# Context chunks held a layer ahead, feature units moved between quantizations, zero matmuls in the small layers

### Which function is being tuned?

```python
# L0_ffn: every activation is quantized by the absolute maximum of the whole tensor
def act_qdq(x):
    scale = max(max(abs(x)) / 32767, 1e-12)
    return clip(round(x / scale), -32768, 32767) * scale
x = act_qdq(x)
up, gate = act_qdq(x @ qdq(w_up).T), act_qdq(x @ qdq(w_gate).T)
gate = act_qdq(gate * u16(sigmoid(gate)))
out = act_qdq(gate * up) @ qdq(w_down).T

# L2_xattn: random features over the context; KV and Z need the context only, not x
rf_q = exp((Q / sqrt(d)) @ projection.T) / sqrt(m)
rf_k = exp((K / sqrt(d)) @ projection.T)
KV, Z = rf_k.T @ V, sum(rf_k)
out = (rf_q @ KV) / (rf_q @ Z + 1e-6)
```

### Which lines change?

`HeldChunk` gives the first chunk of L0_ffn and of L2_xattn, and the projection, buffers of their own, that live a layer longer; the loads are issued at the start of the layer before (L0_attn, and after the expert weights in L1_ffn), where `load_weights` of the projection is left out. In L0_ffn the feature units are placed anew among the absolute maxima. `keep_busy` puts n matmuls of zeros (bf16, 128 x 128 by 128 x 512, written to a PSUM bank that nothing reads then) into TensorE's program; 26 calls of 2 to 28 matmuls stand in the small layers. L0_ffn, L1_attn and L2_xattn get none.

```diff
+HELD_FOR = {"L0_attn": "L0_ffn", "L1_ffn": "L2_xattn"}

+    def keep_busy(self, pe, bank, n):
+        for _ in range(n):
+            pe.matmul(self.ps[:, bank, :], self.net.zeros_bf[:, 0:P], self.net.zeros_bf[:, :], start=True, stop=True,
+                      skip_group_check=True)
...
+class HeldChunk:
+    TILES, M = 7, 64
...
+    def load(self, sp):
...
+        sp.dma_start(self.projection[:, :, :].rearrange("p c m -> p (c m)"), self.net.ins["pack_L2_xattn"])\
+          .then_inc(self.loaded[0], 16)
+        sp.dma_start(self.ctxT[:, :, :], ctxT[:, :, m * n * P:(m + 1) * n * P]).then_inc(self.loaded[1], 16)
+        sp.dma_start(self.ctx[:, :, 0:D], ctx[:, m * n:(m + 1) * n, :]).then_inc(self.loaded[2], 16)
...
 # QuantizedGatedLayer (L0_ffn), tensor
         f.start(pe)
+        f.logits(pe, 0, 0, 4)
         self.absmax.tensor(pe, 0)
-        f.logits(pe, 0)
+        f.logits(pe, 0, 4)
         self.x_turned.tensor(pe, L["quantized"], 1)
...
         f.logits(pe, 1)
+        self.absmax.tensor(pe, 2)
         f.sums(pe, 0)
-        self.absmax.tensor(pe, 2)
-        f.logits(pe, 2)
         f.sums(pe, 1)
         self.absmax.tensor(pe, 3)
+        f.logits(pe, 2)
+        self.absmax.tensor(pe, 4)
         f.sums(pe, 2)
-        self.absmax.tensor(pe, 4)
...
 # SelfAttention (L0_attn, L2_attn), tensor
         self.scores(pe, 1)
+        L.keep_busy(pe, 7, 5)
...
             last.then_inc(L["pT_in_psum"], 1)
+            L.keep_busy(pe, 7 if u == 0 else 1, 4)
...
+        else:
+            L.keep_busy(pe, 1, 8)
         self.output(pe, self.units - 1)
+        if not meanwhile:
+            L.keep_busy(pe, 1, 2)
...
 # ExpertLayer (L1_ffn), tensor; L2_attn, L3_attn and L3_ffn begin likewise
+        L.keep_busy(pe, 0, 7)
         self.norm.tensor(pe)
+        L.keep_busy(pe, 0, 3)
         self.net.wait_weights(pe, L.name)
...
 # Float8Layer (L2_ffn), tensor
+        L.keep_busy(pe, 2, 4)
         self.norm.tensor(pe)
         for k in range(2):
             self.absmax.tensor(pe, k)
+            L.keep_busy(pe, 2, 16 - 4 * k)
...
             .then_inc(L["y_in_psum"], 1)
+        L.keep_busy(pe, 2, 8)
...
 # LinearAttention (L3_attn), tensor
+        L.keep_busy(pe, 4, 28)
         pe.wait_ge(L["attended"], 1)
...
             .then_inc(L["y_in_psum"], 1)
+        L.keep_busy(pe, 4, 10)
...
 # AdaptedExpertLayer (L3_ffn), tensor
             if e >= 2:
+                L.keep_busy(pe, 7, 3)
                 pe.wait_ge(L["adapted_ready"], e - 1)
...
+        L.keep_busy(pe, 7, 24)
         self.h_turned.tensor(pe, L["h_summed"], E + 1)
+        L.keep_busy(pe, 7, 2)
```

More of the change, by code:

```diff
@@ L163, in __init__ @@
         self.loaded = [nc.alloc_semaphore(f"{n}_weights_loaded") for n in LAYERS]
+        self.held = None
         self.first_loaded = nc.alloc_semaphore("x_and_consts_loaded")
@@ L1464, in sync @@
     def sync(self, sp):
+        self.net.held.load(sp)
         self.net.load_weights(sp, LAYERS.index(self.L.name) + 1)
@@ L1495, in tensor @@
         self.attended.tensor(pe, L["attended"], self.att.units)
+        L.keep_busy(pe, 0, 2)
         self.attended.wait(pe)
         project(pe, L.ps[:, 6, 0:D], self.oT, self.w("W_o", c=DC), slice(0, D)).then_inc(L["y_in_psum"], 1)
+        L.keep_busy(pe, 0, 4)
     def scalar(self, act):
@@ L1587, in tensor @@
         project(pe, L.ps[:, 6, 0:D], xnT, self.w("Wv", c=DC), slice(0, D)).then_inc(L["v_in_psum"], 1)
+        L.keep_busy(pe, 0, 5)
         pe.wait_ge(L["kT_ready"], DC)
@@ L1622, in vector, with __init__ @@
         o.after(dve.tensor_tensor(net.x[:, :], net.x[:, :], self.w("bout"), ALU.add))
+class HeldChunk:
+    TILES, M = 7, 64
+    def __init__(self, net, ctx, layer, first):
+        nc, self.net, self.layer, self.first = net.nc, net, layer, first
+        self.ctxT = ctx.enter_context(nc.sbuf_tensor(f"{layer}_held_ctxT", [P, DC, self.TILES * P], F32))
+        self.ctx = ctx.enter_context(nc.sbuf_tensor(f"{layer}_held_ctx", [P, self.TILES, D + 1], F32))
+        self.projection = ctx.enter_context(nc.sbuf_tensor(f"{layer}_held_projection", [P, DC, self.M], F32))
+        self.loaded = [nc.alloc_semaphore(f"{layer}_held_{n}_loaded") for n in ("projection", "ctxT", "ctx")]
+    def load(self, sp):
+        n, m = self.TILES, self.first
+        ctxT = self.net.ins["ctxT"].rearrange("(c p) t -> p c t", p=P)
+        ctx = self.net.ins["ctx"].rearrange("(j p) d -> p j d", p=P)
+        sp.dma_start(self.projection[:, :, :].rearrange("p c m -> p (c m)"), self.net.ins["pack_L2_xattn"])\
+          .then_inc(self.loaded[0], 16)
+        sp.dma_start(self.ctxT[:, :, :], ctxT[:, :, m * n * P:(m + 1) * n * P]).then_inc(self.loaded[1], 16)
+        sp.dma_start(self.ctx[:, :, 0:D], ctx[:, m * n:(m + 1) * n, :]).then_inc(self.loaded[2], 16)
 class FeatureSums:
@@ L1636, in __init__, with wait_loaded @@
         self.first, self.count = self.SHARES[L.name]
-        ring = min(self.RING, self.count)
-        self.ctxT = [L.sb(f"ctxT{c}", [P, DC, self.TILES * P]) for c in range(ring)]
-        self.ctx = [L.sb(f"ctx{c}", [P, self.TILES, D + 1]) for c in range(ring)]
+        self.held = L.net.held if L.net.held and L.net.held.layer == L.name else None
+        ring = range(1 if self.held else 0, min(self.RING, self.count))
+        self.ctxT = ([self.held.ctxT] if self.held else []) + [L.sb(f"ctxT{c}", [P, DC, self.TILES * P]) for c in ring]
+        self.ctx = ([self.held.ctx] if self.held else []) + [L.sb(f"ctx{c}", [P, self.TILES, D + 1]) for c in ring]
         self.rf = [L.sb(f"rf{c}", [P, self.TILES * self.M]) for c in range(2)]
[L1641 to L1644, removed]
+        self.projection = self.held.projection if self.held else L.sb("projection", [P, DC, self.M])
     def load_projection(self, sp):
+        if self.held:
+            return
         sp.dma_start(self.projection[:, :, :].rearrange("p c m -> p (c m)"), self.net.ins["pack_L2_xattn"])\
           .then_inc(self.L["projection_loaded"], 16)
+    def wait_loaded(self, eng, which, i):
+        c, before = i % self.RING, i // self.RING
+        if self.held and c == 0:
+            if before == 0:
+                eng.wait_ge(self.held.loaded[1 if which == "ctxT" else 2], 16)
+            else:
+                eng.wait_ge(self.L[f"{which}_loaded{c}"], 16 * before)
+        else:
+            eng.wait_ge(self.L[f"{which}_loaded{c}"], 16 * (before + 1))
     def load(self, sp, i):
+        if i == 0 and self.held:
+            return
         L, n, c = self.L, self.TILES, i % self.RING
@@ L1671, in start, with logits @@
                   skip_group_check=True)
-    def logits(self, pe, i):
+    def logits(self, pe, i, k0=0, k1=TILES):
         L, M, c = self.L, self.M, i % self.RING
-        if i == 0 and L.name != "L2_xattn":
-            pe.wait_ge(L["projection_loaded"], 16)
-        pe.wait_ge(L[f"ctxT_loaded{c}"], 16 * (i // self.RING + 1))
+        if i == 0 and k0 == 0:
+            pe.wait_ge(self.held.loaded[0] if self.held else L["projection_loaded"], 16)
+        self.wait_loaded(pe, "ctxT", i)
         if i:
             pe.wait_ge(L["rf_ready"], i)
-        for k in range(self.TILES):
+        for k in range(k0, k1):
             for e in range(DC):
@@ L1684, in logits @@
                                  self.projection[:, e, :], start=k == 0 and e == 0, stop=e == 1, skip_group_check=True)
-        last.then_inc(L["logits_in_psum"], 1)
+        if k1 == self.TILES:
+            last.then_inc(L["logits_in_psum"], 1)
     def exponents(self, act, i):
@@ L1700, in sums @@
             pe.wait_ge(L["feature_ones_ready"], 1)
-        pe.wait_ge(L[f"ctx_loaded{c}"], 16 * (i // self.RING + 1))
+        self.wait_loaded(pe, "ctx", i)
         pe.wait_ge(L["rf_ready"], i + 1)
@@ L1978, in sync @@
             sp.dma_start(self.W2[:, e, :, :], w2[:, e, :, :]).then_inc(L[f"W2_loaded{e}"], 16)
-        self.net.load_weights(sp, LAYERS.index(L.name) + 1)
+        self.net.held.load(sp)
     def gpsimd(self, pool):
@@ L2150, in tensor @@
         L, M, f = self.L, self.M, self.features
-        proj = self.net.w(L.name, "projection", c=DC)
-        self.net.wait_weights(pe, L.name)
+        proj = f.projection
         f.start(pe)
@@ L2288, in tensor @@
         L, xnT = self.L, self.norm.xnT
+        L.keep_busy(pe, 4, 7)
         self.norm.tensor(pe)
+        L.keep_busy(pe, 4, 3)
         self.net.wait_weights(pe, L.name)
@@ L2384, in tensor @@
         L, xnT, E = self.L, self.norm.xnT, self.E
+        L.keep_busy(pe, 3, 7)
         self.norm.tensor(pe)
+        L.keep_busy(pe, 3, 3)
         self.net.wait_weights(pe, L.name)
@@ L2499, in bass_perceiver_kernel @@
         for name in LAYERS:
+            if name in HELD_FOR:
+                kept = ctx.enter_context(ExitStack())
+                net.held = HeldChunk(net, kept, HELD_FOR[name], FeatureSums.SHARES[HELD_FOR[name]][0])
             with Layer(net, name) as L:
@@ L2507, in bass_perceiver_kernel @@
                 block.tensor(step.tensor)
```

(3 more changed lines are left out.)

### What did one profiled run look like?

How to read it: one execution, slowest core, us unless ns; L and a number is a source line. 1 busy time by engine, 2 the same in 40 slices (tenths; PEclk the granted TensorE clock), 3 DMA queues, 4 the chain that set the end, 5 groups by cost and what they waited for, 6 DMA issues and landing times. The chain is left out here.

```text
span 1726.9 us, 48550 instructions
## 1 busy us (share of the span) xinstructions
PE 1569.3 (91%) x19973; PEld 1362.8 (79%) x19973; DVE 1021.3 (59%) x1427; ACT 954.8 (55%) x1834; POOL 697.5 (40%) x625
## 2 busy tenths in 40 slices
PE   6999999999777999999999897987499999999965
PEld 5888888888556888888888686876388888888852
DVE  7667787774446877667766252013576666666622
ACT  4677777777313466666666522211167777777742
POOL 5655555551004655555553000000275555555202
PEclk9999999999977999999999998978699999999986
DMA  7665555554045676555554345590365555555430
GB/s 179 176 185 131 127 133 125 127 125 102 1 157 121 182 202 152 143 139 138 142 141 117 96 168 189 202 326 15 95 171 148 135 133 128 131 130 133 102 104 4
DMA packets 149245, 235.42 MB, mean 136 GB/s; under 512 B 24200, under 2 KB 64516, under 8 KB 148100
## 3 DMA queue, kind: packets, MB, share of 16 engines
q1 hardware_dynamic: 141090, 225.09, 49.8%
q10 hardware_dynamic: 7938, 7.23, 1.6%
HBM read 107.06 MB, written 0.23 MB: 62 GB/s over the span
## 5 line engine op out<-in xcount | busy, mean ns | idle before, releaser
L1288 DVE TENSOR_REDUCE L_xattn_maxima<-L_xattn_ps 128x4 f32<-128x1024 f32 x588 | 691.2, 1218 | 337.9 <-PE L_xattn_ps L861 334.1
L1050 ACT ACTIVATE L_xattn_p_ring<-L_xattn_ps 128x512 f32<-128x512 f32 x1176 | 677.6, 598 | 301.5 <-PE L_xattn_ps L910 286.1
L910 PE MATMUL L_xattn_ps<-L_xattn_q_packed,L_xattn_k_packed 128*128 128x256 f32 x2352 | 457.8, 298 | 8.6 <-ACT L_xattn_p_ring L1050 4.7
L910 PEld LDWEIGHTS L_xattn_ps<-L_xattn_q_packed,L_xattn_k_packed 128*128 128x128 f32 x2352 | 337.9, 190 | 65.0 <-issue 29.6
L946 PE MATMUL L_xattn_ps<-L_xattn_p_ring,L_xattn_v_ring 128*17 128x128 f32 x9408 | 289.3, 273 | 1.0 <-ACT L_xattn_p_ring L1050 1.0
L1222 POOL TENSOR_TENSOR L_xattn_k_ring<-L_xattn_k_full,consts 128x512 fp32r<-128x512 f32 x147 | 154.7, 1053 | 279.2 <-ACT L_xattn_k_full L1063 157.8
L829 PE MATMUL L_xattn_ps<-L_xattn_ctx_halves,L_xattn_w_halves 128*128 128x256 f32 x1764 | 261.5, 286 | 0.5 <-POOL L_xattn_ctx_halves L1207 0.4
L946 PEld LDWEIGHTS L_xattn_ps<-L_xattn_p_ring,L_xattn_v_ring 128*17 128x17 f32 x9408 | 242.4, 97 | 23.6 <-ACT L_xattn_p_ring L1050 1.6
L833 PE MATMUL L_xattn_ps<-L_xattn_w_halves,L_xattn_ctx_halves 128*128 128x256 f32 x1764 | 259.9, 285 | 0.0
L829 PEld LDWEIGHTS L_xattn_ps<-L_xattn_ctx_halves,L_xattn_w_halves 128*128 128x128 f32 x1764 | 233.7, 194 | 3.7 <-issue 1.8
L833 PEld LDWEIGHTS L_xattn_ps<-L_xattn_w_halves,L_xattn_ctx_halves 128*128 128x128 f32 x1764 | 232.6, 192 | 2.2 <-issue 0.4
(11 more groups left out here) (365 smaller groups left out, 1109.2 us busy)
## 6 DMA issues: line engine op xcount, KB each, us to landing
L_xattn_k_packed<-L_xattn_k_ring SPq DMA_DIRECT2D x588, 128.0 KB, 2.4
L_xattn_ctx_chunk<-in_ctx_chunks SPq DMA_DIRECT2D x147, 256.0 KB, 3.2
L_xattn_k_packed<-L_xattn_k_ring SPq DMA_DIRECT2D x588, 64.0 KB, 2.1
L_ffn_W<-in_experts_W SPq DMA_DIRECT2D x16, 1024.0 KB, 12.8
L_xattn_mask_chunk<-L_xattn_mask ACTq DMA_DIRECT2D x49, 128.0 KB, 3.1
L_xattn_ctxT<-in_ctxT SPq DMA_DIRECT2D x7, 896.0 KB, 8.5
L_xattn_ctx<-in_ctx SPq DMA_DIRECT2D x7, 896.0 KB, 7.0
weights<-in_pack_L_attn SPq DMA_DIRECT2D x10, 512.0 KB, 4.3
```

Source lines behind the costliest of these rows:

```text
L910: last = pe.matmul(L.ps[:, bank, d * 2 * S:(d + 1) * 2 * S], self.k_packed[s][:, quarter, d, half * P:(half + 1) * P], q[:, 2 * pair:2 * p ...
L1050: act.activation(self.p[t % P_RING][:, 4 * quarter:4 * quarter + 4, :], L.ps[:, E_BANK[unit], :].rearrange("p (h n) -> p h n", n=S), ACT.Exp)\
L1288: dve.tensor_reduce(out[:, 4 * v:4 * v + 4], L.ps[:, M_BANK + 2 * v:M_BANK + 2 * v + 2, :] .rearrange("p b (k n) -> p (b k) n", k=2), AX_X ...
```

### How long did it take before?

| what | value |
|---|---|
| median of 3 runs | 1737.86 us (1735.96 to 1740.72) |
| profiled execution, its time | 1728.72 us |
| its span in the profile | 1726.9 us |
| mean granted TensorE clock | 0.947 of full |
| busy share: TensorE, VectorE, ScalarE, GpSimd | 91%, 59%, 55%, 40% |
| granted clock 470 to 480 and 480 to 490 us (L0_attn's end, L0_ffn's start) | 0.59, 0.50 |
| granted clock 1130 to 1140 us (L2_xattn) | 0.50 |
| granted clock 1680 to 1690 us (L3_attn) | 0.50 |

### What did the forecast say?

Where the change acts, the kernel was taken as a chain of small steps bound by latencies, TensorE at half clock and twice a load. 13 + 10 + 10 - 3 = 30 us faster gave 1708 us, between 1694 and 1726 us.

### Faster or slower?

Faster: a run takes 1.6% less time than it did.

The changed kernel takes 1710.04 us (median of 4 runs, 1706.42 to 1712.14) where the kernel before takes 1738.30: ratio 0.9837, 95% interval 0.9814 to 0.9859, 28.3 us faster. So medians decide on the sum, and the traces are used layer by layer.

The account below looks back on a forecast made before the run.

Parts of the forecast that it names:

- the 30 us: Whole kernel: 13 us in L0_ffn, 10 in L2_xattn, 10 from zero matmuls, less 3 for zeros that overrun their wait.
- held chunks and new order were put at 23 us: L0_ffn and L2_xattn: 13 us from held chunk and reordered units, plus 10 us from held chunk and held clock.
- L0_ffn, forecast 13 us: L0_ffn: logits moved into norm and quantization about 6 us, sums behind gate's maximum 3, products at faster clock 2.5 and 2.
- Each named part: L0_ffn: logits about 6 us, sums behind the gate's maximum 3, last product about 2.5, up and gate products 2.
- L2_xattn, forecast 10 us: L2_xattn: 4 us of wait for the first chunk gone, and two times 2.9 us from logits at held clock.
- the clock would hold because the layer before is busy: L2_xattn: starting at once after busy L1_ffn, logits of 6.24 us take 3.34, gaining two times 2.9 us.
- The zeros, forecast 10 us less 3 us of overrun: L1_ffn, L2_attn, L2_ffn, L3_attn, L3_ffn: zero matmuls hold the clock mostly, 10 us gained; overrunning zeros cost about 3 us.
- The way to the other side: Small layers: half-clock zeros, up to 0.59 us each, outlast waits, adding some 30 us; held chunks return 13; slower 0.06.

### Why was the prediction right?

The time forecast, 1708 us, is 2 us from the measured 1710.04; the 30 us are made of parts of which two were too large and one too small. That the sum came so close is partly luck: held chunks and new order were put at 23 us and measured 15.5 alone, the zeros at 10 less 3 for zeros that outlast their waits and measured 13.3 alone, and the two errors cancel.

The main cause: the change is two independent gains of about equal size. Held chunks and new order without zeros took 1723.96 us (15.5 us faster than 1739.43) at a clock of 0.943 to 0.947, hardly above the 0.938 to 0.944 before; zeros without held chunks took 1726.17 us (13.3 us faster) at a clock of 0.965 to 0.971. Together that is 28.8 us, and the change measured 28.3.

Where the gain lies is read from eight traces: two of the kernel before, one of the changed kernel, and one each with zeros alone, with no zeros, with zeros of 8 columns, with L0_ffn's old order, and with eight more zeros behind L1_ffn. "Zeros" in the table are those of 512 columns:

| layer | us with the named part | us without it |
|---|---|---|
| L0_ffn, held chunk and new order | 42.72 to 44.49 (4 traces) | 53.18 to 54.52 (3); held chunk, old order 50.62 (1) |
| L2_xattn, held chunk | 54.09 to 56.99 (5) | 62.10 to 62.14 (3) |
| L2_attn, zeros | 29.78 to 29.90 (4) | 32.31 to 34.75 (4) |
| L3_ffn, zeros | 34.97 to 38.30 (4) | 37.80 to 39.88 (4) |
| L0_attn, zeros | 33.94 to 36.78 (4) | 33.23 to 40.22 (4) |
| L1_attn, no part of the change | 68.61 to 70.64 (8) | |

The first three stand clear of the spread between traces; the other three do not.

**L0_ffn, forecast 13 us, 10.5 in the traces (53.23 to 42.72 us).** The three other traces with held chunk and new order give 8.7 to 9.1 us. Each named part came. The quantized rows waited 6.19 us for the first logits before and 0.06 after. The gate's maximum waited 3.16 us behind the sums (499.41 to 502.57) and now 0.05 (493.85 to 493.90). The products of up and gate fell from 6.13 to 4.56 us, the last product from 5.49 to 2.87. That is 13.4 us. The step that failed was one left out: the change moves the last sums behind the last maximum, so they stand ahead of the last transposes. They took 5.84 us at a granted clock of 0.55, and the transposes waited from 510.65 to 513.73, 3.1 us that before were 0.06. Most of this is the clock: with the 3.26 us that the first sums of the layer took, they would have ended at 511.22, an estimate, and held up the transposes by 0.6 us. How the 10.5 us divide between the held chunk and the new order is open: with the old order put back alone the kernel took 1711.80 us, not told apart from 1710.04, but L0_ffn took 50.62 us in its one trace.

**L2_xattn, forecast 10 us, 6.2 in the traces (62.10 to 55.94 us).** The wait for the first chunk went as forecast: the first logits began 4.72 us into the layer before and 0.22 after. The step that failed was that the clock would hold because the layer before is busy: the first logits took 4.80 us (3.34 was hoped for) and the second 6.21, as before. In all five traces with a held chunk the clock fell by the second logits at the latest (4.82 to 6.21 us). Nor would a full clock have brought all of the forecast: in the run without zeros the first logits took 3.24 us, and TensorE then waited 2.72 us for the second chunk, which is not held. Taking one load out of the chain brings up the next.

**The zeros, forecast 10 us less 3 us of overrun, 13.3 us measured alone.** The 7 us that were left of this term are about half of what the timed runs show: it was scaled from one 10 us stretch of L2_attn. L2_attn alone gave 4.6 us: its granted clock went from 0.66 to 0.94 and its outputs from 3.43 and 3.56 us to 1.85 and 1.93. With the same zeros 8 columns wide the clock was 0.65 there, the layer 34.75 us and the kernel 1721.61 us, not told apart from 1723.96 without zeros and 11.6 us behind the changed kernel. The Trainium skill says of TensorE's clock that "the default state is throttled, and activity releases the throttle" (TensorE: Matmul & The Clock Gate, What's actually happening); these two runs agree with its second half, 0.65 against 0.94, and no run here shows the first. The traces do not show where all of the 13.3 us lie: with zeros alone L1_ffn, L2_attn, L2_ffn, L3_attn and L3_ffn are together 9.0 us shorter than in the first trace of the kernel before, L0_attn is 3.6 us longer, and the spans differ by 0.7 us: the traced execution before was 10.7 us faster than the 1739.43 that the timed runs are compared with, and the one with zeros alone 1.8 us slower than its median.

**The way to the other side, zeros that stay at half clock and outlast their waits (1755 us), did not come, but it is there in three places.** Timeline of the kernel before and then of the changed kernel at the end of L3_ffn:

```profile
1713.43 1.97 PE L263 MATMUL L_ffn_ps<-consts,L_ffn_h 128*128 128x128 f32 x8 [6.89 <-POOL L_ffn_h L2380]
...
1716.57 5.97 PE L284 MATMUL L_ffn_ps<-weights,L_ffn_hT 128*128 128x256 f32 x16 [1.17 <-ACT L_ffn_hT L272]
```

```profile
1687.46 7.00 PE L141 MATMUL L_ffn_ps<-zeros_bf 128*128 128x512 bf16 x24
...
1690.05 2.35 POOL L2450 TENSOR_TENSOR L_ffn_h<-L_ffn_h,L_ffn_weighted 128x1024 f32<-128x1024 f32 x1 [0.24 <-ACT L_ffn_weighted L2499]
1694.30 1.04 PE L273 MATMUL L_ffn_ps<-consts,L_ffn_h 128*128 128x128 f32 x8
...
1696.51 3.73 PE L294 MATMUL L_ffn_ps<-weights,L_ffn_hT 128*128 128x256 f32 x16 [0.74 <-ACT L_ffn_hT L282]
```

The sum that the transposes need is ready at 1692.40 and they start at 1694.30, behind 24 zeros that ran partly at half clock (0.76 over their 7.00 us): 1.9 us lost. The transposes and the product then take 1.04 and 3.73 us where they took 1.97 and 5.97, so 3.2 us come back.

The other two places are zeros behind a layer's last product, which hold up the barrier before the next layer. At the end of L0_attn in the changed kernel:

```profile
476.46 1.91 PE L141 MATMUL L_attn_ps<-zeros_bf 128*128 128x512 bf16 x4
...
479.33 0.43 DVE L231 BATCH_NORM_STATS2 L_ffn_stats<-x_rows 128x6 f32<-128x256 f32 x1 [2.21 <-PEq L153]
```

Four zeros at a granted clock of 0.50 took 1.91 us (0.48 each, where the prediction had up to 0.59), and the wait from the layer's last addition to the next norm rose from 1.21 to 2.21 us. Behind L3_attn ten zeros took 3.12 us, and that wait rose from 1.38 to 2.68. In this trace the three places cost 1.9, 1.0 and 1.3 us, 4.2 together where the prediction allowed 3.

L0_attn, which the prediction left as it was, took 34.79 us in the changed kernel instead of 33.23: besides those zeros, the clock fell at its start (0.66 from 445 to 450 us). In the run with eight more zeros behind L1_ffn, whose program is the same up to there, it did not fall (1.00), the four zeros took 1.03 us, and the layer took 33.94 us. So 0.9 us of it is a difference between executions. In the other variants its length goes with the clock granted to it: 36.78 us at 0.83 with zeros alone, 37.68 at 0.73 without zeros and 40.22 at 0.67 with narrow ones, against 33.23 at 0.93 before. Why the clock fell there is open.

### What carries over to other kernels?

Where a chain of small steps leaves TensorE idle and the granted clock is well below 1.00, unread zero matmuls in the waits can be worth more than one stretch suggests, if their number is cut so that they end before the wait does at half clock too; those behind a layer's last product hold up the barrier. Before a layer's length in one trace is called a gain, compare it with a second trace: L1_attn, which nothing here touches, took 68.6 to 70.6 us. When a unit of filler work is moved from one place in an in-order engine's program, look at what stands behind its new place: here 3 us were gained at the gate's maximum and 3 us lost at the end of the same layer. When a load is taken out of the chain, look for the load behind it before counting the time that faster work would bring.

### What was not expected of the hardware?

- In L2_xattn the clock fell from full to half within logits that kept TensorE busy (4.80 us, then 6.21), after 7.07 us of products in L1_ffn and an idle time of 1.7 us. With zeros in that idle time it fell a few microseconds later (3.25, then 4.82 us), but so it did in two runs without them there (3.24, then 5.63 and 5.31), so neither the zeros nor the idle time is shown to be the reason.
- Two profiles of the kernel before agree within 0.05 us in L0_attn, L0_ffn, L2_xattn and L2_attn and differ by 1.1 to 1.5 us in L3_attn, L3_ffn and L0_xattn, and yet both executions (1728.72 and 1730.65 us) were faster than every timed one (1735.96 to 1743.52).
- Some 196 zero matmuls of 512 columns in the trace have 55 us of recorded TensorE time, the engine's whole busy time rose by 29.0 us (1569.3 to 1598.4), and the kernel is faster with them.
